# Fourier tower kernel: in the forward transform, a pair's last quarter is turned by TensorE and copied by ScalarE, and its products along an image row contract 64 columns in one pass

**Trace summary.** How to read it: one execution, slowest core, us unless ns; L and a number is a source line. 1 busy time by engine, 2 the same in 40 slices (tenths; PEclk the granted TensorE clock), 3 DMA queues, 4 the chain that set the end, 5 groups by cost and what they waited for, 6 DMA issues and landing times.

```text
span 7523.2 us, 324467 instructions
## 1 busy us (share of the span) xinstructions
PE 5966.5 (79%) x141357; PEld 3713.8 (49%) x141357; DVE 5038.2 (67%) x7560; ACT 4478.9 (60%) x4373; POOL 523.1 (7%) x271
## 2 busy tenths in 40 slices
PE   5699978856888778757888788658888788877777
PEld 3577744345666533355666434456665222224444
DVE  3377789955888799846888799648888322224444
ACT  2266655534777655445777655437777899974444
POOL 3300000032000000040000000230000000000000
PEclk8899999988999999979999999879999999998888
DMA  7577789998999999898999999899999544430000
GB/s 195 178 273 275 275 307 315 312 301 313 386 385 380 351 317 313 287 337 335 382 383 388 328 313 314 288 318 378 380 382 379 189 158 157 157 113 5 4 4 4
DMA packets 483675, 2042.48 MB, mean 271 GB/s; under 512 B 64912, under 2 KB 262416, under 8 KB 380176
## 3 DMA queue, kind: packets, MB, share of 16 engines
q1 hardware_dynamic: 483472, 2039.61, 74.9%
HBM read 1261.45 MB, written 775.95 MB: 271 GB/s over the span
## 4 chain that ended last, share of the span: by engine, by line
PE 48%; DMA 22%; ACT 11%; issue 11%; DVE 6%; POOL 2%; ACTq 1%; SPq 1%; DVEq 0%; POOLq 0%
DMA arena<-field 14%; PE ps L732 10%; PE ps L716 8%; PE ps L832 7%; DMA tok<-spectra 7%; PE ps L825 6%; PE ps L903 3%; ACT arena L1399 3%; DVE arena L1707 3%; PE ps L849 3%; ACT arena L1420 3%; ACT arena L1429 2%; PE ps L814 2%; PE ps L912 2%; ACT arena L1312 2%
## 5 line engine op out<-in xcount | busy, mean ns | idle before, releaser
L1399 ACT ACTIVATE arena<-ps,small 128x1024 f32<-128x1024 f32 x1024 | 1081.8, 1107 | 573.3 <-PE ps L832 522.9
L1319 ACT ACTIVATE arena<-arena,norm 128x1024 f32<-128x1024 f32 x784 | 909.4, 1232 | 739.5 <-DMA arena<-field 715.2
L1772 DVE BATCH_NORM_STATS2 stats_ax<-arena 128x6 f32<-128x512 f32 x2048 | 1261.4, 677 | 128.4 <-ACT arena L1399 122.0
L1312 ACT ACTIVATE arena<-arena,norm 128x1024 f32<-128x1024 f32 x768 | 909.6, 1234 | 461.9 <-DMA arena<-field 461.7
L832 PEld LDWEIGHTS ps<-cst,arena 32*64 32x64 f32 x65536 | 796.6, 133 | 452.2 <-issue 400.5
L825 PE MATMUL ps<-arena,pw 64*64 64x512 f32 x6144 | 810.2, 633 | 246.8 <-ACT arena L1399 242.2
L1693 DVE STREAM_TRANSPOSE arena<-arena 128x1024 f32<-128x1024 f32 x784 | 905.9, 1224 | 38.4 <-ACT arena L1319 38.4
L832 PE MATMUL ps<-cst,arena 32*64 32x64 f32 x65536 | 845.1, 235 | 50.3 <-issue 50.3
L716 PE MATMUL ps<-arena,cst 64*32 64x512 f32 x6272 | 598.6, 593 | 312.2 <-DVE arena L1707 312.2
L732 PE MATMUL ps<-arena,cst 32*32 32x256 f32 x25088 | 760.1, 383 | 51.9 <-issue 28.5
L1782 DVE COPY arena<-ps 128x512 f32<-128x512 f32 x1024 | 634.1, 679 | 144.8 <-PE ps L861 144.6
(11 more groups left out here) (347 smaller groups left out, 6188.9 us busy)
## 6 DMA issues: line engine op xcount, KB each, us to landing
arena<-field SPq DMA_DIRECT2D x448, 2048.0 KB, 9.4
field<-arena SPq DMA_DIRECT2D x256, 2048.0 KB, 12.4
products<-arena SPq DMA_DIRECT2D x128, 1024.0 KB, 8.9
arena<-products SPq DMA_DIRECT2D x256, 512.0 KB, 12.6
spectra<-arena SPq DMA_DIRECT2D x192, 512.0 KB, 4.0
tok<-spectra SPq DMA_DIRECT2D x96, 1024.0 KB, 12.2
arena<-in_wr SPq DMA_DIRECT2D x32, 512.0 KB, 10.6
arena<-in_wi SPq DMA_DIRECT2D x32, 512.0 KB, 12.3
```

What stands on the lines that cost most here:

```text
L1312: act.activation(v, v, func, bias=norm[:, 1:2], scale=norm[:, 0:1]).then_inc(s_h.sem, 1)
L1319: act.activation(a_x[buf][:, cols], a_y[buf][:, cols], func, bias=norm[:, 1:2], scale=norm[:, 0:1]).then_inc(a_h.sem, 1)
L1399: act.activation(c_o[1 - buf][:, o:o + 2 * BANK], ps[:, bank:bank + 2, :].rearrange("p a b -> p (a b)"), ACT.Identity, bias=layer_bias).th ...
L1772: dve.bn_stats(stats[:, 8 - 8 * buf + n, :], c_o[1 - buf][:, n * BANK:(n + 1) * BANK]).then_inc(c_bn.sem, 1)
```

**Old kernel.**

- median of 3 runs: 7513.01 us (7508.83 to 7516.77)
- profiled execution: its own time, its span: 7525.12 us, 7523.2 us
- busy in the span: PE, DVE, ACT: 5966.5, 5038.2, 4478.9 us
- L732 PE matmuls (rows): x25088, 760.1 us busy
- L716 PE matmuls (columns): x6272, 598.6 us busy
- L1693 DVE turns of a quarter: x784, mean 1224 ns
- L1319 ACT activations of a quarter: x784, mean 1232 ns

**Computes.**

```python
def _spectral_conv(h, w1, w2):
    xf = jnp.fft.rfft2(h)
    top = jnp.einsum('bixy,ioxy->boxy', xf[:, :, :M1, :M2], w1)
    bot = jnp.einsum('bixy,ioxy->boxy', xf[:, :, -M1:, :M2], w2)
    ...
    return jnp.fft.irfft2(of, s=(h.shape[-2], h.shape[-1]))
...
for l in range(LAYERS):
    sc = _spectral_conv(h, w1r[l] + 1j * w1i[l], w2r[l] + 1j * w2i[l])
    pw = jnp.einsum('bihw,oi->bohw', h, pw_w[l]) + pw_b[l][None, :, None, None]
    y = sc + pw
    mean = y.mean(axis=(0, 2, 3), keepdims=True)
    var = y.var(axis=(0, 2, 3), keepdims=True)
    y = (y - mean) * jax.lax.rsqrt(var + EPS)
    y = y * gamma[l][None, :, None, None] + beta[l][None, :, None, None]
    h = jax.nn.gelu(y, approximate=False)
```

**Modification.** The last quarter's turn on VectorE is dropped. TensorE turns it with eight 128 x 128 transposes (`turn_last`, after the first quarter's row products) into the PSUM banks 6 and 7; ScalarE copies them to a new buffer `a_hp` (`a_turned`, after the second quarter of the next pair's Gelu); and TensorE's row products of that quarter (`rows_last`) contract 64 columns at once, so that there are 8 matmuls of the program where there were 16. ScalarE writes the last quarter of the Gelu in another order of the pixels. The semaphores that VectorE's second turn (L1707) waits for are raised for each half of the channels, where all four were raised at the end.

```diff
--- before.py
+++ after.py
@@ -54,6 +54,7 @@
         f[:, :, wh, 0] = cy[32 * wh:32 * wh + 32]
         f[:, :, wh, 1] = -sy[32 * wh:32 * wh + 32]
     out["col_fwd"] = f.reshape(128, -1)
+    out["col_fwd_wide"] = np.tile(np.concatenate([cy, -sy], axis=1), (2, 1))
 
     order = [16 * (hr // 8) + 8 * hh + hr % 8 for hh in range(2) for hr in range(32)]
     f = np.zeros((2, HH, 2, 2, NX))
@@ -236,6 +237,7 @@
         stats_ax = sb("stats_ax", [128, B // 2 * C])
         stats = stats_ax[:, 0:16 * 6].rearrange("p (a b) -> p a b", b=6)
         norm = sb("norm", [128, 2])
+        a_hp = sb("a_hp", [128, 1024])
         pair_stats = sb("pair_stats", [128, NP, 2])
         spread_stats = sb("spread_stats", [128, 8])
         small = sb("small", [128, 16])
@@ -290,8 +292,10 @@
 
         a_ld = dma_sem("a_ld", 1, 0)
         a_h = sem("a_h", 4)
-        a_t1 = sem("a_t1", 4, 4, "vector")
-        a_f1m = [sem(f"a_f1m{g}") for g in range(4)]
+        a_t1 = sem("a_t1", 3, 3, "vector")
+        a_tp = sem("a_tp")
+        a_te = sem("a_te")
+        a_f1m = [sem(f"a_f1m{g}", 1, 1, "tensor") for g in range(4)]
         a_t2 = sem("a_t2", 2, 2, "vector")
         a_f2m = [sem(f"a_f2m{b}") for b in range(2)]
         a_f2e = sem("a_f2e", 2, 2, "vector")
@@ -732,15 +736,36 @@
                                     mm = pe.matmul(ps[32 * j:32 * j + 32, 2 * ch + q // 2, 256 * (q % 2):256 * (q % 2) + 256],
                                                    cs["col_fwd"][32 * g:32 * g + 32, 32 * wh:32 * wh + 32],
                                                    a_hT[32 * g:32 * g + 32, o:o + 256], start=(wh == 0), stop=(wh == 1))
-                                    if q == 3 and wh == 1 and hh == 1:
-                                        mm.then_inc(a_f1m[g].sem, 1)
+
+                    def turn_last():
+                        pe.wait_ge(*a_h.at(it, 4))
+                        pe.sem_inc(pe_waits, 1)
+                        for i in range(8):
+                            mm = pe.transpose(ps[:, 6 + i // 4, i % 4 * 128:i % 4 * 128 + 128], a_x[buf][:, 3072 + 128 * i:3200 + 128 * i], cs["ident"])
+                        mm.then_inc(a_tp.sem, 1)
+
+                    def rows_last():
+                        pe.wait_ge(*a_te.at(it))
+                        pe.sem_inc(pe_waits, 1)
+                        for ch in range(2):
+                            for hh in range(2):
+                                for pos in range(2):
+                                    j = 2 * (pos ^ (hh * exchanged)) + hh
+                                    mm = pe.matmul(ps[32 * j:32 * j + 32, 2 * ch + 1, 256:512].rearrange("p (h c e) -> p h e c", h=4, e=2),
+                                                   cs["col_fwd_wide"][HALF[hh], :],
+                                                   a_hp[HALF[hh], :].rearrange("p (i b a c) -> p b a i c", i=8, b=2, a=2)[:, pos, ch],
+                                                   start=True, stop=True)
+                                mm.then_inc(a_f1m[2 * hh + ch].sem, 1)
 
                     if prev:
                         columns(0)
                         columns(1)
                     if cur:
-                        for q in range(4):
-                            rows(q)
+                        rows(0)
+                        turn_last()
+                        rows(1)
+                        rows(2)
+                        rows_last()
                 staggered(pe, count, slot)
 
             a_phase(0, XT, 0)
@@ -1314,9 +1339,19 @@
             def a_gelu(it, buf, func, q):
                 if q == 0:
                     act.wait_ge(*a_ld.of(it, buf))
-                    act.wait_ge(*a_t1.at(it - 2, 4))
+                    act.wait_ge(*a_t1.at(it - 2))
                 cols = slice(q * 1024, (q + 1) * 1024)
-                act.activation(a_x[buf][:, cols], a_y[buf][:, cols], func, bias=norm[:, 1:2], scale=norm[:, 0:1]).then_inc(a_h.sem, 1)
+                src, dst = a_y[buf][:, cols], a_x[buf][:, cols]
+                if q == 3:
+                    src, dst = src.rearrange("p (g i w) -> p i g w", g=2, i=8), dst.rearrange("p (i g w) -> p i g w", g=2, i=8)
+                act.activation(dst, src, func, bias=norm[:, 1:2], scale=norm[:, 0:1]).then_inc(a_h.sem, 1)
+
+            def a_turned(it):
+                act.wait_ge(*a_tp.at(it))
+                for e in range(2):
+                    for ch in range(2):
+                        act.wait_ge(*a_f1m[2 * e + ch].at(it - 1))
+                act.activation(a_hp[:, :], ps[:, 6:8, :].rearrange("p a b -> p (a b)"), ACT.Copy).then_inc(a_te.sem, 1)
 
             def a_phase(first, count, func, stored=None):
                 for q in range(4):
@@ -1326,9 +1361,13 @@
                 with act.Fori(0, count // 2 - 1) as j:
                     for u in range(2):
                         for q in range(4):
+                            if q == 2:
+                                a_turned(first + 2 * j + u)
                             a_gelu(first + 2 * j + u + 1, 1 - u, func, q)
+                a_turned(first + count - 2)
                 for q in range(4):
                     a_gelu(first + count - 1, 1, func, q)
+                a_turned(first + count - 1)
 
             act.wait_ge(*n_dve.at(0))
             a_phase(0, XT, ACT.Identity)
@@ -1687,7 +1726,7 @@
                 def a_slot(p, buf, prev, cur):
                     it = base + p
                     if cur:
-                        for q in range(4):
+                        for q in range(3):
                             dve.wait_ge(*a_h.at(it, q + 1))
                             dst = a_hT.rearrange("p (v h c e) -> p h e v c", v=2, h=32, c=32)[:, 8 * q:8 * q + 8]
                             dve.transpose(dst, a_x[buf][:, 1024 * q:1024 * q + 1024]).then_inc(a_t1.sem, 1)
```

**Forecast.** TensorE's chain of waits was taken to bound the forward slot. Transposes 0.98 + wide products 0.38 + switches 0.1 - old quarter 0.95 = +0.5 us, over 196 slots +100 us: 7610 us, range 7555 to 7670.

**Effect.** The kernel now needs 2.2% more time.

The changed kernel takes 7684.14 us (median of 4 runs, 7677.05 to 7688.05) where the kernel before takes 7514.89 us (4 runs beside it): 169 us more, a ratio of 1.0224 (95% interval 1.0207 to 1.0242). The forecast had the side right and the size wrong: +97 us, with a range that ended at 7670.

The account below looks back on a forecast made before the run.

Parts of the forecast that it names:

- TensorE's path closes the slot, VectorE is only nearly as tight: Forward transform: the chain of waits closes the 8.3 to 8.4 us slot through TensorE; VectorE is busy 97% of the stage.
- Eight transposes cost 0.98 us: TensorE's path in a forward slot: eight added full-size transposes take 0.98 us, from sixteen in 1.97 in the inverse transform.
- Two switches of tile shape cost 0.1 us together: TensorE's path in a forward slot: emptying the array at two switches of tile shape adds an estimated 0.1 us.
- The first half of the wide products costs 0.38 us and 0.95 goes with the old quarter, a net of -0.57: End of TensorE's row products: 8 wide instructions add 0.38 us at the columns' rate; the last quarter's removal saves 0.95.
- VectorE's relief is worth nothing to the slot: Forward slot: the turn of about 1.2 us comes off an engine with slack, leaving VectorE some 7.3 us of work.
- The signals by halves take the second half of the wide products off the path: Before VectorE's second turn: only the first half of the wide products, 8 instructions of 256 columns, precedes the waiting turn.
- The copy stays off the path: ScalarE, forward transform: the copy of about 1.05 us is covered by TensorE's second and third quarters' rows, about 1.9 us.
- The strongest way to the other side: Forward slot: transposes under half price and an early VectorE start give about 8.0 us, -60 us; faster by over 0.2%: 0.10.

**Why the change made the kernel slower, and by more than forecast.**

The main cause of the 169 us is TensorE's own path in the forward transform. A slot there, the work on one pair of images, is a closed chain: the first half of VectorE's second turn, which turns the result of the row products (1.26 us), the columns (3.05), the row products, and back to the second turn. The change put eight full-size transposes on that chain, 1.02 us, added 0.30 us where the shape of the tiles changes, took 0.49 us off its end, and spared it a wait of 0.07 us for VectorE. The slot went from 8.36 to 9.11 us, 147 us over 196 slots. With one transpose in place of eight, 141 us came back. That the transposes cost what they do is shown by the run that took seven of them away; the 0.30 us is read from the starts in the trace, and no run took a change of shape away alone.

- **TensorE's path closes the slot, VectorE is only nearly as tight: held.** The old kernel with VectorE's turn of the last quarter cut to a sixteenth took 7491.6 us beside 7517.2, so relieving VectorE of most of a turn was worth 26 us, 0.08 us a slot. In the changed kernel the freed time became a wait: VectorE's idle time ahead of its second turn rose from 71 to 465 us.
- **Eight transposes cost 0.98 us: held.** They took 1.02, from the start of the first to the start of the next row products. With one transpose the piece was 0.26 us: each further one costs 0.109, and the block 0.15 on top.
- **Two switches of tile shape cost 0.1 us together: this is the step that failed.** The measured cost is 0.30 us beside the transposes' 1.02, in which the way back is counted already (eight at 0.109 us would be 0.87, so the changes cost 0.45 us in all). The path has three of them and not two: into the transposes, back out of them, and from the 32 x 32 tiles of the third quarter to the 64 x 32 tiles of the wide products, which the forecast put at nothing. It is no wait for ScalarE: with the copy cut to 0.22 us the 1.89 stayed. The first quarter took 1.02 us up to the transposes where it takes 0.88 up to another quarter, and the second and third took 1.89 up to the wide products where they take 1.73 in the old kernel when it does not wait for VectorE. The missing 0.20 us a slot is 39 us of the 72 us by which the forecast was too low. The Trainium skill, "TensorEngine Tiling (Array Packing)", Key Properties, says that changing the tiling mode drains TensorE. The trace agrees in that groups of products of one shape start 0.22 us apart, and the last group ahead of another shape starts 0.35 us before it.
- **The first half of the wide products costs 0.38 us and 0.95 goes with the old quarter, a net of -0.57: nearly held, in part by luck.** The net was -0.49, which is 16 us more over the slots. Both sizes were taken from rates, and a rate leaves out the end: up to VectorE's start the old last quarter took 1.29 us and the new half takes 0.80. Both end with one whole instruction of 0.38 us (383 ns in the mean of the row products before, 385 ns of the wide ones) and VectorE's start behind it, so each size was 0.3 to 0.4 us too small and the two errors nearly cancelled. The Trainium skill, "TensorE: Matmul & The Clock Gate", Step-by-step: what each phase is for, says that the drain of one matmul overlaps the next, so that only an isolated one pays it. The trace agrees in that groups follow each other every 0.22 us within a quarter, while from the start of the old quarter's last group to VectorE's start there are 0.65 us.
- **VectorE's relief is worth nothing to the slot: close.** It was worth 0.07 us, the wait of TensorE's fourth quarter, which the sum did not count. The forecast also left VectorE some 7.3 us of work in a slot; from 353 of 364 us busy and a turn of 1.22 us it comes to 6.9, and 7.0 was measured (278 of 364 us in slots of 9.11). Nothing hangs on it. In all the slot grew by 1.02 + 0.30 - 0.49 - 0.07, that is 0.75 us before the terms are rounded, where 0.5 was forecast.
- **The signals by halves take the second half of the wide products off the path: held.** With the signals moved to the end, the piece grew from 0.64 to 1.12 us and the kernel to 7769.9 us, 86 us more.
- **The copy stays off the path: held in the steady slot, missed at the start of a layer.** Cut from 1.02 to 0.22 us it changed the time by 1.4 us. But in two of the layers' starts it stood in ScalarE's order behind a Gelu that waited for its load, and TensorE waited for it, 15.2 us in all, with slower columns behind each wait. With the copy ahead of the Gelu the kernel took 7664.0 us, 20 us less. The forecast had spread the slot's loss over 196 slots and had no term for the starts; 22 of the 169 us are not in the 0.75 us of the steady slot, and this move gave 20 of them back.
- **The strongest way to the other side, transposes at under half their price: did not happen.** Behind the small tiles eight took 1.02 us, about what they take in the inverse transform (sixteen in 1.97 us).

What stays open: no run kept one tile shape throughout, so that the changes of shape make the 0.30 us rests on the starts and on the waits that were ruled out. In the first layer's start TensorE also stopped for 4.19 us in the midst of the wide products, with the copy long done and nothing in the profile that it waited for; no run was made for it. Nor was it found why the columns took 3.2 us in some slots when there was one transpose.

**What to carry to other kernels.**

Before work is moved from one engine to another, follow the chain around the loop once and ask which engine closes it: an engine that is 97% busy can be worth only 0.3% when another's chain is as long. Count every change of tile shape on TensorE's path: here each of the two behind 32 x 32 tiles cost 0.14 to 0.16 us, more than a further transpose (0.109). Where a group of small TensorE instructions is the last thing before a wait, price it as starts plus one whole instruction; cutting the number of instructions shortens only the starts. A copy that a critical engine waits for must not stand, in its own engine's order, behind work that waits for a load; the steady state may hide this, and the first iterations show it.

**What was not expected of the hardware.**

Transposes of 128 x 128 in fp32 start 0.109 us apart in a row. A block of them among 32 x 32 tiles costs about 0.15 us once and 0.14 us on the tiles ahead, and 64 x 32 tiles behind 32 x 32 ones cost 0.16.

A wait of 9 us was followed by slower work. In the changed kernel's layer start the granted clock was 1.00 in the stretch ahead of TensorE's idle time, fell while it was idle, and was 0.50, that is the lower of its two levels (1.2 of 2.4 GHz), in the stretch behind, while the columns took 4.77 us in place of 3.05:

```profile
2690.00:2697.50 7.50, 6.99 (x136) 1.00 1.04 244
2697.50:2706.30 8.80, 0.00 (x0) 0.71 0.99 410
2706.30:2714.00 7.70, 6.94 (x56) 0.50 0.73 253
...
1014.00:1019.00 5.00, 4.80 (x80) 0.56 1.02 198
```

(Stretch and length, PE busy, granted clock, DMA share, GB/s.) So a wait here costs its own length and 1.7 us in the columns behind it alone. The transposes obey the same levels: eight took 1.94 us in the first layer's start at a granted clock of 0.56 (the last row) and 1.09 in the steady slots at 1.00.
